# A cross attention rebuilt on filled 128-row heads, with a tree decoder and joint stages behind the attention loop

## What was changed

Cross attention takes heads in eight groups of four. The rotated q and k are split into high and low parts, stored to DRAM and loaded back so that each head has 64 rows, to which eight rows with the maxima (and zeros up to 128) are appended; the separate matmul for the maxima is gone. Weighing gives each of four heads 32 output partitions. The projection makes q and k already transposed, with a second weight that has the halves swapped. The three phases of different groups run interleaved in steps. The decoder works on half tiles: ScalarE makes eight two-value blends from the lowest bit, and VectorE merges them in a tree by the other three bits; two tiles are decoded in the first write, four in the MLP, two in the second write. Residual and first read are one block, likewise first write and second read, and second write, final norm and output. GpSimd has no part in the writes any more.

```diff
+class Read:
...
+    def stats(self, dve, link, i):
+        dve.wait_ge(self.ydone, i + 1)
+        for o in range(self.n_out):
+            ins = dve.bn_stats(self.st[:, i, o, :], self.y_view(i, o))
+        link(ins)
+        for o in range(self.n_out):
+            ins = dve.bn_aggr(self.mv[:, i, o, :], self.st[:, i, o, :])
+        ins.then_inc(self.var_ready, 1)
+
+    def finish(self, dve, link, i):
+        dve.wait_ge(self.sd_ready, i + 1)
+        rsqrt_newton(dve, link, self.r[:, i], self.sd[:, i], self.mv[:, i, :, 1], self.t[:, i], LN_EPS)
+        if i >= 2:
+            dve.wait_ge(self.yt, self.nb * (i - 1))
+        for o in range(self.n_out):
+            dve.tensor_scalar(self.yn[i % 2][:, o * XH:(o + 1) * XH].rearrange("p (b k j) -> p b k j", b=2, j=32),
+                              self.y_view(i, o), self.mv[:, i, o, 0:1], self.t[:, i, o:o + 1],
+                              ALU.subtract, ALU.mult).then_inc(self.yn_done, 1)
...
+            def residual(i):
                 dve.wait_ge(loaded[i], 16)
-                dve.wait_ge(turned, i + 1)
-                dve.tensor_tensor(x1[:, i, :], pt[i % 2][:], x1[:, i, :], ALU.add).then_inc(added, 1)
-                dve.wait_ge(added, i + 1)
+                for g in range(2):
+                    c = slice(512 * g, 512 * (g + 1))
+                    dve.wait_ge(turned, 2 * i + g + 1)
+                    dve.tensor_tensor(x1[:, i, c], pt[g][:], x1[:, i, c], ALU.add).then_inc(added, 1)
+                dve.wait_ge(added, 2 * i + 2)
                 dve.bn_stats(st[:, i, 0, :], x1[:, i, 0:512])
                 link(dve.bn_stats(st[:, i, 1, :], x1[:, i, 512:1024]))
                 dve.bn_aggr(mv[:, i, :], st[:, i].rearrange("p h s -> p (h s)")).then_inc(var_ready, 1)
-                if i:
+
+            angles()
+            dve.tensor_copy(ident_r[:], ident[:])
+            for i in range(NT + 2):
+                if i < NT:
+                    residual(i)
+                if i == 0:
+                    spread()
+                if i == 1:
+                    dve.wait_ge(consts_in, 16 * len(loads))
+                    deq.make_steps(dve)
+                if i >= 2:
...
+GH = 4
+NG = B * XNH // GH
+RING = 3
+ROWS = 4 * XHD
+STEP = 11
+M_UNITS = ([(3, (j,)) for j in range(GH)] + [(2, (j,)) for j in range(GH)] + [(1, (0, 1)), (1, (2, 3))]
+           + [(0, (0, 1, 2, 3))])
+S_UNITS = ([((j, 0, 0),) for j in range(GH)] + [((j, 1, 0), (j, 3, 3 * P)) for j in range(GH)]
+           + [((0, 2, 0), (1, 2, 2 * P)), ((2, 2, 0), (3, 2, 2 * P))])
+N_S = len(S_UNITS)
+S_FROM = STEP + 4
+PV_FROM = {STEP + 10: 0, STEP + 14: 1, STEP + 17: 2}
+PV_TILES = ((0,), (1, 3), (2,))
+MAX_TURN, OUT_TURN = STEP + 1, 2 * STEP + 9
+ROUNDS = [(0, c, w) for c in range(2) for w in range(2)] + [(1, c, w) for c in range(2) for w in range(2)]
...
+                        src = kept[w, part, f:f + GH * XHD, b * S:(b + 1) * S].rearrange("(j r) t -> r j t", r=XHD)
+                        sp.dma_start(t[g % RING][n * XHD:(n + 1) * XHD].bitcast(F32), src).then_inc(loaded[g], 16)
+
...
+            def project(r):
+                b, c, w = ROUNDS[r]
+                col = w * XH + c * P
+                for n, t in enumerate((qkvT, swapT)):
+                    if r:
+                        pe.wait_ge((prod1, prod2)[n], r)
+                    for ic in range(IC):
+                        ins = pe.matmul(pp[n][:], t[:, ic, col:col + P], inT[:, w * IC + ic, b * S:(b + 1) * S],
+                                        start=ic == 0, stop=ic == IC - 1)
+                    ins.then_inc(proj, 1)
+
...
+                    pe.wait_ge(m_done, n - 1)
+                qt, heads = M_UNITS[u]
+                w = (qt + 1) * P
+                for k, j in enumerate(heads):
+                    o = ps[n % 2][:, k * w:(k + 1) * w]
+                    pe.matmul(o, q_rows(g)[:, j, qt * P:(qt + 1) * P], k_rows(g)[:, j, 0:w], start=True, stop=False)
+                    ins = pe.matmul(o[:, qt * P:w], mask[:], ident_bf[:], start=False, stop=True)
+                ins.then_inc(s_done, 1)
...
+                    o = pe_[n % 2][:, c:c + w]
+                    pe.matmul(o, k_rows(g)[:, j, kt * P:(kt + 1) * P], q_rows(g)[:, j, kt * P:S], start=True, stop=False)
+                    ins = pe.matmul(o[:, 0:P], ident_bf[:], mask[:], start=False, stop=True)
+                ins.then_inc(e_done, 1)
...
+            def weigh(g, stage):
...
+                    for j in range(GH):
+                        u, c = [(u, c) for u, parts in enumerate(S_UNITS) for jj, k, c in parts if (jj, k) == (j, kt)][0]
+                        ins = pe.matmul(p_w[32 * j:32 * (j + 1), kt * P:S], v_aug[:, b * QT + kt, hg * GH + j, :],
+                                        pT[:, u, c:c + S - kt * P], start=kt == 0, stop=kt == 2)
+                ins.then_inc(pv_done, 1)
+
...
+                for n, (t, tab, done) in enumerate(((t1, cosT, prod1), (t2, sinT, prod2))):
+                    dve.wait_ge(proj, 2 * r + n + 1)
+                    dve.tensor_tensor(t[:], pp[n][:], tab[:, b * S:(b + 1) * S], ALU.mult).then_inc(done, 1)
+
+            def low(r):
+                dve.wait_ge(hi_done, r + 1)
+                if r >= 2:
+                    dve.wait_ge(stored[r - 2], 32)
+                dve.tensor_tensor(lo[r % 2][:], y[:], hi[r % 2][:].bitcast(F32), ALU.subtract).then_inc(lo_done, 1)
...
+            def exponential(g, u):
+                n = g * N_S + u
+                act.wait_ge(e_done, n + 1)
+                if g:
+                    act.wait_ge(pv_done, 3 * (g - 1) + (0 if u < 4 else 1 if u < 8 else 2) + 1)
+                act.activation(pT[:, u, :], pe_[n % 2][:], ACT.Exp, scale=scale).then_inc(exp_done, 1)
...
+    def update(self, dve, i):
+        j = i % 2
+        hv = self.h[:, i].rearrange("p (n c) -> p n c", c=XC)
+        out = self.od[:, i, 0:XH]
+        dve.wait_ge(self.ex, i + 1)
+
+        dve.scalar_tensor_tensor(out=self.bb[j].rearrange("p (s r) c -> p s r c", r=RH)[:, :, :, 0:3],
+                                 in0=self.ab[j].rearrange("p (s r) c -> p s r c", r=RH), scalar=1.0,
+                                 in1=self.nb[:, i, :].rearrange("p (r c) -> p r c", c=3).unsqueeze(1).to_broadcast([P, HS, RH, 3]),
+                                 op0=ALU.subtract, op1=ALU.mult).then_inc(self.b_done, 1)
+        dve.tensor_tensor(hv[:, :, 0:3], hv[:, :, 0:3], self.ab[j], ALU.mult).then_inc(self.kept, 1)
+        dve.wait_ge(self.skip_done, i + 1)
+        dve.wait_ge(self.b_done, i + 1)
+        dve.tensor_tensor(self.bb[j], self.bb[j], out.unsqueeze(2).to_broadcast([P, XH, XC]), ALU.mult).then_inc(self.mul_done, 1)
+
+    def total(self, dve, i):
+        hv = self.h[:, i].rearrange("p (n c) -> p n c", c=XC)
+        dve.wait_ge(self.kept, i + 1)
+        dve.wait_ge(self.mul_done, i + 1)
+        dve.tensor_tensor(hv, hv, self.bb[i % 2], ALU.add).then_inc(self.new, 1)
...
+                for q in range(mlp_quarter(n), mlp_quarter(n + 1)):
+                    deq.blend(act, q)
+            deq.copy(act, 5, p_w, fT)
 
...
+    def blend(self, act, q):
...
+        for t in range(2):
...
+            dst = self.pair[pair % 2] if t else (self.part[pair - 1] if pair else self.sum_of(h))
+            act.activation(dst, self.low[h % 2], ACT.Identity, bias=self.lut[:, o, 2 * k:2 * k + 1],
+                           scale=self.step[:, o, k:k + 1]).then_inc(self.blended, 1)
...
+    def merge(self, dve, q):
+
+        h, pair = q // QUARTERS, q % QUARTERS
+        total, part = self.sum_of(h), self.part
+        if pair == 0:
+            if q in STAGES:
+                self.low_bit(dve, h)
+            self.high_bits(dve, h)
+        dve.wait_ge(self.blended, 8 * h + 2 * pair + 2)
+        self.keep(dve, part[pair - 1] if pair else total, self.mask[0], self.pair[pair % 2])
+        if pair == 1:
+            dve.wait_ge(self.merged, 7 * h + 2)
+            self.keep(dve, total, self.mask[1], part[0])
+        if pair == 2 and QUARTERS * (h + 1) not in STAGES:
+            self.low_bit(dve, h + 1)
+        if pair == 3:
+            dve.wait_ge(self.merged, 7 * h + 5)
+            self.keep(dve, part[1], self.mask[1], part[2])
+            dve.wait_ge(self.merged, 7 * h + 6)
+            self.keep(dve, total, self.mask[2], part[1])
...
+        def _(dve):
+            link = Chain(dve, chain)
+            for q in range(Q_W1, Q_MLP):
+                deq.merge(dve, q)
+            dve.wait_ge(deq.merged, 7 * Q_MLP // QUARTERS)
+            wr.soft_sum(dve, link, 0)
+            wr.rate(dve, 0)
+            wr.skip(dve, 0)
+            for i in range(NT + 2):
+                if i + 1 < NT:
+                    wr.rate(dve, i + 1)
+                if i < NT:
+                    wr.update(dve, i)
+                    if i + 1 < NT:
+                        wr.skip(dve, i + 1)
+                    wr.total(dve, i)
+                if 1 <= i <= NT:
+                    rd.stats(dve, link, i - 1)
```

(258 more changed lines are left out.)

1468 lines of the change are left out of this document (680 added, 788 removed).

## The computation

```python
...
        qkv_in = rat_read(hidden_states, attn_read_w, attn_read_g, attn_read_b, 3)
        attn_out = attention(qkv_in, qkv_w, position_ids)
        hidden_states = rat_write(hidden_states, attn_out, attn_wod_w, attn_wab_w, attn_wab_b, attn_du_w, attn_du_b)
        mlp_in = rat_read(hidden_states, mlp_read_w, mlp_read_g, mlp_read_b, 2)
...
        mlp_out = jax.nn.silu(gate) * up
        hidden_states = rat_write(hidden_states, mlp_out, mlp_wod_w, mlp_wab_w, mlp_wab_b, mlp_du_w, mlp_du_b)
...
        scores = jnp.einsum('bqhd,bkhd->bhqk', q, k) / np.sqrt(HD).astype(np.float32)
        scores = jnp.where(mask, scores, jnp.float32(-1e+30))
        p = jax.nn.softmax(scores, axis=-1)
        o = jnp.einsum('bhqk,bkhd->bqhd', p, v)
...
        delta = jax.nn.softplus(delta_low @ du_w.T + du_b)
...
        A_neg = -jax.nn.softplus(A_logit)
        A_bar = jnp.exp(delta * A_neg)
        B_bar = (A_bar - 1.0) / (A_neg - SSM_EPS) * B_proj
        B_bar_skip = delta * B_skip
...
        return (hs * A_full + out * B_full).reshape(b, l, H * C)
...
        y_l = jnp.einsum('bsi,oi->bso', x, w_l)   # w_l[o, i] = lut4[o, code[o, i]]
...
    x = x + _L0_attn_ref(_layernorm(x, axis=-1), ...)
    x = x + _L0_xattn_ref(_layernorm(x, axis=-1), ...)
    x = x + _L0_ffn_ref(_layernorm(x, axis=-1), ...)
```

## Baseline

| What | us |
| --- | --- |
| measured time, median of 3 runs | 2400.15 (2399.34 to 2403.8) |
| profiled execution: its own time / its span | 2402.57 / 2400.8 |
| busy: TensorE / VectorE / ScalarE / GpSimd | 1953.8 / 1420.2 / 793.9 / 998.6 |

### One profiled run, no edit

How to read it: one execution, slowest core, us unless ns; L and a number is a source line. 1 busy time by engine, 2 the same in 40 slices (tenths; PEclk the granted TensorE clock), 3 DMA queues, 4 the chain that set the end, 5 groups by cost and what they waited for, 6 DMA issues and landing times. The chain is left out here.

```text
span 2400.8 us, 24362 instructions
## 1 busy us (share of the span) xinstructions
PE 1953.8 (81%) x7224; PEld 1183.1 (49%) x7224; DVE 1420.2 (59%) x2176; ACT 793.9 (33%) x1552; POOL 998.6 (42%) x641
## 2 busy tenths in 40 slices
PE   4699999999899999998825789999998526892199
PEld 3366666666666666665525644433333215351144
DVE  6588787778777777886664674333310285405811
ACT  2254544554445455544303401111221313112100
POOL 1254454545444454444310054443850175604630
PEclk9899999999999999999957855555555655996599
DMA  3011011111110111010021000000000100001001
GB/s 128 27 44 44 27 36 44 45 36 36 46 36 27 45 45 42 20 36 27 18 84 70 2 2 0 2 2 2 2 0 19 49 1 1 2 1 79 0 27 44
DMA packets 20619, 71.87 MB, mean 30 GB/s; under 512 B 4596, under 2 KB 5896, under 8 KB 19976
## 3 DMA queue, kind: packets, MB, share of 16 engines
q1 hardware_dynamic: 20488, 70.28, 8.6%
HBM read 61.89 MB, written 8.39 MB: 29 GB/s over the span
## 5 line engine op out<-in xcount | busy, mean ns | idle before, releaser
L602 POOL TENSOR_TENSOR prob<-prob,inv_total 128x512 f32<-128x512 f32 (+3 forms) x256 | 190.0, 746 | 399.8 <-DVE inv_total L537 399.8
L492 DVE SCALAR_TENSOR_TENSOR acc<-pj,sc_o,acc 128x1024 f32<-128x1024 f32 x232 | 293.7, 1278 | 99.3 <-PE pj L623 92.5
L1719 POOL TENSOR_TENSOR dx_w<-dx_w,acc 128x1024 f32<-128x1024 f32 x90 | 225.1, 2501 | 214.8 <-DVE acc L1710 210.5
L492 DVE SCALAR_TENSOR_TENSOR q_acc<-pj,sc_q,q_acc 128x1024 f32<-128x1024 f32 x224 | 286.6, 1279 | 40.2 <-PE pj L623 32.0
L623 PE MATMUL pj<-ctx_hi,w_o 128*128 128x512 f32 x528 | 238.2, 451 | 28.7 <-DVE kv_acc L492 13.5
L623 PE MATMUL pj<-zT_hi,w_q 128*128 128x512 f32 x512 | 225.3, 440 | 2.5 <-DVE q_acc L492 2.1
L623 PE MATMUL pj<-ctx_lo,w_o 128*128 128x512 f32 x528 | 208.0, 394 | 0.0
L676 PE MATMUL ps<-kT,qT 128*128 128x512 f32 (+3 forms) x512 | 187.2, 448 | 25.4 <-issue 13.7
L623 PE MATMUL pj<-zT_lo,w_q 128*128 128x512 f32 x512 | 203.5, 397 | 0.0
L435 ACT ACTIVATE prob<-ps,low_max 128x512 f32<-128x512 f32 (+3 forms) x256 | 134.3, 527 | 163.3 <-DVE low_max L530 146.4
L700 PE MATMUL pv<-probT,v 128*128 128x512 f32 (+3 forms) x512 | 169.6, 433 | 0.0
(11 more groups left out here) (298 smaller groups left out, 3749.3 us busy)
## 6 DMA issues: line engine op xcount, KB each, us to landing
raw_o<-in_w_o SPq DMA_DIRECT2D x33, 512.0 KB, 3.5
raw_q<-in_w_q SPq DMA_DIRECT2D x32, 512.0 KB, 3.6
ln_x<-in_x SPq DMA_DIRECT2D x8, 512.0 KB, 6.5
raw_kv<-in_w_k SPq DMA_DIRECT2D x8, 512.0 KB, 3.5
raw_kv<-in_w_v SPq DMA_DIRECT2D x8, 512.0 KB, 4.5
x<-in_x SPq DMA_DIRECT2D x8, 512.0 KB, 6.9
x_kept<-x SPq DMA_DIRECT2D x1, 4096.0 KB, 11.1
acc<-x_kept SPq DMA_DIRECT2D x1, 4096.0 KB, 12.1
```

The costliest lines, as they stand in the source:

```text
L492: dve.scalar_tensor_tensor(out=dst, in0=pj[slot][:], scalar=scale, in1=dst, op0=ALU.mult, op1=ALU.add).then_inc(evac_v, 1)
L602: pool.tensor_tensor(prob[:, k % PROBS, 0:w], prob[:, k % PROBS, 0:w], inv_total[:, n:n + 1].to_broadcast([P, w]), ALU.mult).then_inc(norm ...
L1719: pool.tensor_tensor(w, w, self.picks[v % 2], ALU.add).then_inc(self.summed, 1)
```

## Measured

The edit saved 19.5% of the run time.

The kernel after takes 1933.59 us (median of 4 runs, 1930.16 to 1936.91) against 2401.83 us of the kernel before in the same series: a ratio of 0.8051, 95% interval 0.8034 to 0.8068. The profiled execution has a span of 1935.2 us. The attention loop ends at about 1205 us in both traces, so all of the gain lies behind it.

| Stage | before, us | after, us | difference |
| --- | --- | --- | --- |
| residual, norm, first read | 129.6 | 101.6 | -28 |
| projection, cross attention (and the load before the write) | 522.6 | 165.2 | -357 |
| first write, second read | 185.9 | 137.7 | -48 |
| MLP | 73.6 | 99.7 | +26 |
| second write, norm, output | 284.1 | 226.0 | -58 |

What follows compares the result with a forecast made beforehand. Behind the loop, it took TensorE at clock 0.50 to bound cross attention, and VectorE and GpSimd sharing one update to bound the writes. Savings 225 + 45 + 75 + 65 + 5 = 415 gave 1985 us; predicted 1990 us, range 1920 to 2130.

Steps and rivals of the forecast that it cites:

- Filled operands raise the clock: Cross attention: 64- and 32-row operands filled to 128 bring the clock from 0.50 up as in the loop, 0.95; otherwise about 2150 us.
- Cross attention from some 505 to about 280 us: Projection and cross attention together, including doubled q and k projection, DRAM round trip and drain: a saving of 225 us.
- the weighing keeps its columns: Cross attention: the weighing, 60.4 us in its widest form at half clock, keeps its column count; no separate saving given.
- VectorE alone is shorter than VectorE with GpSimd: First write with second read: VectorE without GpSimd's adds runs its operations shorter; block from 195 to 120 us.
- The joint blocks: Barriers removed, chains overlapped: residual with read 130 to about 85 us, first write/second read 195 to 120, last block 271 to about 205.
- The MLP near 85 us: MLP stays near 85 us, as four tiles of decoding fill VectorE and ScalarE there; counted as 5 us in the sum.

## Review

### Why the prediction was right, and where its sizes were off

The main cause: cross attention, which was bound by TensorE at half clock (0.50), is bound by TensorE at full clock (1.00) in its steady part, with weight loads hidden behind matmuls, the weighing of four heads at the same time and the maxima matmul gone. Together with the projection it went from 522.6 to 165.2 us, which is 357 of the 466 us between the two profiled spans. In TensorE's busy time the weighing went from 160.7 to 25.2 us, the maxima matmul from 80.4 us to nothing and the score matmuls of both passes from 161.6 to 99.5 us, 278 us together.

- **Filled operands raise the clock: right in the outcome, but not the whole rule.** The prediction took the clock of the loop, 0.95 with 128-row matmuls, for cross attention, and the trace shows 1.00 in the steady part instead of 0.50. Leaving out only the 56 zero rows cost 30 us in the execution with the trace (1963.76 us; the others took up to 1998.42 us), with stretches at 0.50 in which TensorE was busy throughout; at 64 rows, where the maxima are no longer taken off, the clock stayed at 0.50 for 180 us and the kernel took 2058.03 us. In the old kernel, 128-row score matmuls alone left the clock at 0.50 (2375.72 us); with the 32-row maxima matmul gone too it rose to between 0.77 and 0.94 (2250.04 us). So the 32-row matmul had to go as well as the 64-row scores; whether the weighing's 17 columns still cost clock there is not shown. Two rows limit the rule. In that same run the clock was 0.50 from 1400 to 1450 us, where all operands had 128 rows and TensorE was busy 36.27 of 50 us; and with 64-row scores and the four heads' weighing on the same output partitions the mean was 0.82. What sets the level stays open. The Trainium skill, page "TensorE: Matmul & The Clock Gate", section "What's actually happening", says that the clock follows how busy TensorE has been. The trace agrees that there are two levels, but here TensorE was busy 40 of 40 us at 0.50 with 72 rows and 19.96 of 20 us at 1.00 later in the same kernel, so busy time as the profile shows it did not tell the level.
- **Cross attention from some 505 to about 280 us: the mis-sized term.** It came to 165. Two things were not in the sum. First, "the weighing keeps its columns" overlooked that its four heads have separate output partitions: with those shared, the kernel took 1983.04 us, 49 more, eight matmuls took 3.62 instead of 1.06 us, and the whole weighing was busy 76.7 instead of 25.2 us. Second, narrow operands also cost hidden weight loads: at half clock a score matmul of 128 columns with its mask took 0.62 us with 64 rows and 0.35 us with 72; at full clock it took 0.42 us with 64 rows and takes 0.18 us with 128. An estimate from these: 256 such pairs at 0.24 us each are some 61 us; with the 49 us that is most of the 115 us by which the forecast of 280 was too high. The Trainium skill, page "TensorEngine Tiling (Array Packing)", section "Key Properties", says that different tiles can load and multiply in parallel, and that changing the tiling mode drains the engine; the 1.06 us and the 0.62 us fit both.
- **VectorE alone is shorter than VectorE with GpSimd: right.** With GpSimd kept busy beside the first write the kernel took 1990.11 us, 56 more, and a 1024-column multiply went from 1218 to 2287 ns. The Trainium skill, page "GPSIMD Engine Reference", section "1. Specifications", says that GpSimd shares its SBUF interfaces with VectorE, and that VectorE's instructions in a two-port mode or with two inputs from SBUF contend with it. The trace agrees: the statistics, which have one input and read it out of TensorE's results, kept their length (419 ns, 422 without GpSimd).
- **The joint blocks: right in direction, too large.** The prediction gave 45, 75 and 65 us for the three blocks; measured were 28, 48 and 58. Decoding of two tiles now stands on VectorE ahead of each write, which may be part of it; the first block has no decoding and fell short too, and no run shows why.
- **The MLP near 85 us: wrong in direction.** It was forecast to gain 5 us and lost 26 (73.6 to 99.7 us), as four tiles are decoded there and TensorE waits 23.3 us for them. Part of the miss is a reading: the prediction started from 90 us, since it put the end of the MLP at 2130 us, and the second write's first matmul stands at 2116.7 us. That moving the decoder still paid is likely and not shown: in the old kernel, once the clock had risen, VectorE was busy 48.33 of 50 us in a stretch of cross attention, most of it with the decoder's picks.

That the sum came so near is luck in part: the two errors had opposite signs. Cross attention gained some 130 us more than forecast, the rest some 80 less, which left 1934 us against the predicted 1990. Left open is how the 357 us divide between clock, weight loads and parallel weighing, since they do not add: with 64 rows and shared output partitions together the kernel took 2057.97 us, no more than with 64 rows alone. Nor do these two edits bring the old stage back: it then took 291.3 us, still 231 less than before. No run puts back the maxima matmul, the order of the phases, the separate blocks or the old decoder.

### What to carry to other kernels

When TensorE is busy all through a stage and its granted clock is at 0.50, look at the operands before the instruction count: here going back from 128 rows to 64 in the scores cost 124 us, while the maxima matmul that was saved had been busy 80 us. Some 60 to 94 of the 124 us came back with 72 rows, so try the step past 64 rows first, and then the zero rows. Small outputs that can stand on separate output partitions are worth issuing next to each other (1.06 instead of 3.62 us for eight matmuls). Work taken off a shared path (GpSimd beside VectorE) shortens the operations that remain, but the work moved elsewhere must be charged to the stage that receives it.

### What the runs showed of the hardware that was not expected

Zero rows are not idle weight: the same products ran at full clock with 128 rows and partly at half clock with 72, TensorE busy in both. And a longer weighing, one head behind the other, went with a higher clock: with 64-row scores the mean was 0.58 with separate output partitions and 0.82 with shared ones, and cross attention took 288.9 and 291.3 us, almost the same. So a narrow operand does not fix the clock by itself; what stands beside it counts.
